# Where the group-norm statistics of a two-layer Fourier and scan kernel are taken, and the shape of its input half-steps

**Profiler page.** The page is one execution under the profiler, slowest core; times in us unless marked ns, Lnnn a source line. Parts: engine busy times, 40 slices in busy tenths (PEclk is TensorE's granted clock), DMA queues, the critical chain, the costliest instruction groups (busy, mean ns, idle before and its releaser), DMA issues.

```text
span 4437.4 us, 39805 instructions
## 1 busy us (share of the span) xinstructions
PE 3733.5 (84%) x12644; PEld 1609.7 (36%) x12644; DVE 3336.1 (75%) x4760; ACT 1753.3 (40%) x2430; POOL 409.6 (9%) x428
## 2 busy tenths in 40 slices
PE   4548689997999779987999869988899969997888
PEld 1216333333444323332444423332344424433322
DVE  3345479997888569987878759989778837898776
ACT  4543367683111157785111137778011104573000
POOL 0000000002122000001221100000312100002231
PEclk6559889998999889998999979999899979999999
DMA  9981688798999888788999998878899973456999
GB/s 336 317 322 50 213 303 282 253 315 300 351 346 353 317 318 282 254 299 285 369 344 346 342 324 278 280 264 308 317 349 353 330 240 105 125 178 233 407 411 402
DMA packets 355646, 1308.84 MB, mean 295 GB/s; under 512 B 43255, under 2 KB 45047, under 8 KB 289903
## 3 DMA queue, kind: packets, MB, share of 16 engines
q1 hardware_dynamic: 223342, 870.02, 56.9%
q10 hardware_dynamic: 132096, 436.28, 25.7%
HBM read 840.57 MB, written 465.58 MB: 294 GB/s over the span
## 4 chain that ended last, share of the span: by engine, by line
PE 54%; DVE 15%; DMA 14%; ACT 7%; issue 6%; ACTq 1%; POOL 1%; SPq 1%; DVEq 0%; POOLq 0%
PE bank L708 13%; PE bank L679 10%; PE bank L642 7%; PE bank L711 4%; DVE ring L1288 4%; PE bank L660 4%; PE bank L663 3%; DMA Z<-gate_d 3%; PE bank L562 3%; DMA ring<-in_x 3%; DMA Y<-proj_d 2%; PE bank L594 2%; PE bank L602 2%; PE bank L584 2%; DMA Y<-in_basis 2%
## 5 line engine op out<-in xcount | busy, mean ns | idle before, releaser
L708 PE MATMUL bank<-Z,wup 128*128 128x512 f32 x2048 | 984.2, 620 | 214.9 <-DVE ring L1288 115.2
L1288 DVE TENSOR_TENSOR ring<-ring,bank 128x1024 f32<-128x1024 f32 x512 | 601.6, 1216 | 303.8 <-PE bank L711 292.9
L708 PEld LDWEIGHTS bank<-Z,wup 128*128 128x128 f32 x2048 | 387.6, 195 | 696.7 <-issue 498.4
L642 PE MATMUL bank<-Z,wpool 128*128 128x512 f32 x1024 | 506.6, 618 | 106.1 <-issue 57.6
L732 ACT ACTIVATE Z<-ring 128x2048 bf16<-128x2048 f32 x256 | 488.2, 1907 | 106.0 <-ACT Z L739 56.8
L679 PE MATMUL bank<-Y,taps 128*128 128x512 f32 x1040 | 473.4, 597 | 4.4 <-ACT Y L857 4.4
L1016 DVE TENSOR_TENSOR Z<-ring 128x1024 f32<-128x1024 f32 x256 | 312.6, 1221 | 188.3 <-DMA ring<-in_x 186.1
L938 POOL TENSOR_TENSOR Y<-Y,Z 128x512 f32<-128x512 f32 x128 | 176.2, 1377 | 2972.5 <-DMA Z<-gate_d 2972.2
L562 PE MATMUL bank<-ring,wproj 128*32 128x512 f32 x2048 | 303.6, 719 | 114.3 <-DMA ring<-in_x 67.8
L642 PEld LDWEIGHTS bank<-Z,wpool 128*128 128x128 f32 x1024 | 196.6, 195 | 408.0 <-issue 333.2
L660 PE MATMUL bank<-Y,wscan 128*128 128x512 f32 x512 | 307.8, 683 | 19.4 <-ACT Y L854 19.4
(11 more groups left out here) (163 smaller groups left out, 4383.0 us busy)
## 6 DMA issues: line engine op xcount, KB each, us to landing
ring<-in_x SPq DMA_DIRECT2D x512, 1024.0 KB, 8.1
out<-ring ACTq DMA_DIRECT2D x256, 1024.0 KB, 8.9
Z<-pool_d SPq DMA_DIRECT2D x256, 512.0 KB, 4.7
pool_d<-Z SPq DMA_DIRECT2D x128, 512.0 KB, 3.8
proj_d<-Z ACTq DMA_DIRECT2D x128, 256.0 KB, 5.9
sum_d<-Z SPq DMA_DIRECT2D x128, 256.0 KB, 4.3
gate_d<-Z ACTq DMA_DIRECT2D x128, 256.0 KB, 4.0
Z<-sum_d ACTq DMA_DIRECT2D x128, 256.0 KB, 6.0
```

Source lines behind the costliest of these rows:

```text
L642: mm(dst, wpool[:, h, o * P:(o + 1) * P], pl[j % 2][:, h, :], start=h == 0, stop=False)
L708: mm(bank[:, 2 * pair[e] + m, :], wup[:, h * P:(h + 1) * P], up[p % 2][:, a:a + 512], start=True, stop=False)
L1288: tt(xv, xv, bank[:, 2 * pair:2 * pair + 2, :].rearrange("p k n -> p (k n)"), ALU.add).then_inc(s["added"], 1)
```

**Old kernel.**

| what | value |
|---|---|
| median of 3 runs | 4432.32 us (4423.78 to 4437.83) |
| the profiled execution: time, span | 4439.21 us, 4437.4 us |
| PE, DVE, ACT, POOL busy | 84%, 75%, 40%, 9% |
| granted TensorE clock, mean | 0.916 |
| DMA, mean over the span | 295 GB/s, 1308.84 MB |

**Task.**

```python
# x: [4, 256, 256, 256] f32 (batch, channel, row, column)
# layer 0: 16 mixed channels, gain on their spectrum, mixed back, residual
xp  = einsum('bchw,mc->bmhw', x, w_in)                    # m = 16
fs  = fftshift(fft2(xp, norm='ortho'))
enh = (abs(fs) + 1e-8) * gain * exp(1j * angle(fs))
x_enh = ifft2(ifftshift(enh), norm='ortho').real
x   = x + einsum('bmhw,cm->bchw', x_enh, w_out)
# layer 1: one mean and variance for each batch, 2x2 pooling, conv, four scans, gate, upsampling, residual
y = (x - mean(x, (1, 2, 3))) * rsqrt(var(x, (1, 2, 3)) + 1e-5) * gn_w + gn_b
y = y.reshape(B, C, 128, 2, 128, 2).mean(axis=(3, 5))
y, gate = split(einsum('oc,bchw->bohw', w_in1, y), 2)     # 128 channels each
y = silu(depthwise_conv3x3(y))
y = 0.5 * (bidirectional_scan_rows(y) + bidirectional_scan_columns(y))
y = einsum('oc,bchw->bohw', w_out1, y * sigmoid(gate))
out = x + resize(y, (B, C, 256, 256), 'bilinear')
```

**Modification.** The statistics steps of the next batch move out of the beginning of stage D: to the end of stage B for batch 0, and into units 50 to 61 of stage E for the others, where the Gram products follow the output products of the same unit. Their tiles have four buffers instead of two, the Gram products use PSUM banks 6 and 7, and the Fourier pieces are spread over 48 units of E instead of 64. In stage D the 12 half-steps that ran beside the statistics are spread over the second part of the layer: 32 half-steps in 36 steps instead of 20. A half-step takes eight rows of one half of the channels instead of four rows of both halves. In stage A the row of pooled sums is written to DRAM at half-step 39 as before, but read back at 47, and what uses it (`finish_gains`) runs at half-step 58 on VectorE instead of 42.

```diff
 def halves_in_layer(s):
     if s < 32:
-        return [12 + s]
-    return range(44 + 20 * (s - 32) // 36, 44 + 20 * (s - 31) // 36) if s < 68 else []
+        return [s]
+    return range(32 + 32 * (s - 32) // 36, 32 + 32 * (s - 31) // 36) if s < 68 else []
 def pieces_of(i):
-    return range(PIECES * i // 64, PIECES * (i + 1) // 64)
+    return range(PIECES * i // 48, PIECES * (i + 1) // 48) if i < 48 else ()
+FIRST_STAT = 50
+def stat_of(i):
+    return [i - FIRST_STAT] if 0 <= i - FIRST_STAT < 8 else []
...
-        xe_t = [yv(q * 1024, 1024) for q in range(2)]
-        xq_t = [yv(2048 + q * 1024, 1024) for q in range(2)]
+        xe_t = [yv(q * 1024, 1024) for q in range(4)]
+        xq_t = [yv(4096 + q * 1024, 1024) for q in range(4)]
...
# SyncE: input loads
-                        sp.dma_start(ring[:, q, :].rearrange("p (h n) -> p h n", h=2),
-                                     x[b, :, i * 1024:(i + 1) * 1024].rearrange("(h p) n -> p h n", p=P)).then_inc(s[f"x_in{q}"], 16)
+                    p, h = divmod(i, 2)
+                    sp.dma_start(ring[:, q, :], x[b, h * P:(h + 1) * P, p * 2048:(p + 1) * 2048]).then_inc(s[f"x_in{q}"], 16)
...
+            def fetch_rowb():
                 sp.wait_ge(s["rowb_out"], 16)
...
+            def start_stats(b):
+                for q in range(2):
+                    sp.wait_ge(s[f"xe_out{q}"], 128 * (b + 1))
+                if b:
+                    sp.wait_ge(s["up_rows"], 32 * (b - 1) + 24)
+            def load_stats(b, it):
+                if it >= 4:
+                    sp.wait_ge(s["st_done"], 8 * b + it - 3)
+                sp.dma_start(xe_t[it % 4], xe_d[b]...[:, it * 1024:(it + 1) * 1024])
+                for j in range(2):
+                    sp.dma_start(xq_t[it % 4][:, j * 512:(j + 1) * 512], second[2 * (it % 2) + j])
+            def store_parts(b):
+                for sem, i, src in (("part_a", 0, 0), ("part_a", 3, 0), ("part_a", 5, 0), ("part_b", 1, 1), ("part_b", 4, 1), ("part_c", 2, 2)):
+                    sp.wait_ge(s[sem], b + 1)
+                    sp.dma_start(ps_d[b, i].rearrange("m (g n) -> (m g) n", g=8), part[src]).then_inc(s["ps_out"], 16)
...
# SyncE, stage E
                             for n in pieces_of(i - 2):
                                 around_piece(other, n)
+                            if i == FIRST_STAT - 2:
+                                start_stats(other)
+                                for it in range(4):
+                                    load_stats(other, it)
+                            for it in stat_of(i - 2):
+                                if it + 4 < 8:
+                                    load_stats(other, it + 4)
                         load_upto(use_of["E", b, i] + SLOTS - 2)
                     if other is not None:
-                        for i in (62, 63):
-                            for n in pieces_of(i):
-                                around_piece(other, n)
+                        store_parts(other)
...
# TensorE
             def project(b, p):
-                src = [x_ready(pe, "A", b, 2 * p + e) for e in range(2)]
                 for h in range(2):
+                    src = x_ready(pe, "A", b, 2 * p + h)
                     for k in range(4):
-                        a = h * 1024 + k % 2 * 512
-                        last = mm(bank[32 * k:32 * k + 32, 7, :], wproj[:, h, :], src[k // 2][:, a:a + 512], start=h == 0, stop=h == 1)
+                        last = mm(bank[32 * k:32 * k + 32, 7, :], wproj[:, h, :], src[:, k * 512:(k + 1) * 512], start=h == 0, stop=h == 1)
+            def gram_step(b, it):
+                q = it % 4
+                pe.wait_ge(s[f"st_in{q}"], 48 * (2 * b + it // 4 + 1))
+                if it:
+                    pe.wait_ge(s["st_done"], 8 * b + it)
...
+                for h in range(2):
+                    px = slice(h * 512, h * 512 + 512)
+                    mm(bank[:, 6 + h, :], gram[:, :], xe_t[q][:, px], start=True, stop=False)
+                    last = mm(bank[:, 6 + h, :], twice[:, :], xq_t[q][:, px], start=False, stop=True)
+                last.then_inc(s["gram_ps"], 1)
...
# TensorE, stage E, behind the output products of unit i
                             for m in pieces_of(i):
                                 fourier(other, m)
+                            for it in stat_of(i):
+                                gram_step(other, it)
+                            if i == FIRST_STAT + 9:
+                                total(other)
...
# ScalarE, stage E
+                            if i == FIRST_STAT + 9:
+                                split_a(other)
+                            if i == FIRST_STAT + 11:
+                                split_b(other)
...
# VectorE, stage E: ahead of the adds of unit i, and behind them
+                            for it in stat_of(i - 1):
+                                stat_cross(other, it)
+                            for it in stat_of(i):
+                                stat_pool(other, it)
...
+                            if i == FIRST_STAT + 8:
+                                stat_sums(other)
+                            if i == FIRST_STAT + 10:
+                                stat_variance(other)
+                            if i == FIRST_STAT + 11:
+                                stat_norm(other)
```

More of the change, by code:

```diff
@@ L245, in build @@
         rawpool = yv(3328, 512).rearrange("p (t n) -> p t n", t=2)
-        xe_t = [yv(q * 1024, 1024) for q in range(2)]
-        xq_t = [yv(2048 + q * 1024, 1024) for q in range(2)]
-        vsum = [yv(4096 + q * 512, 512) for q in range(2)]
-        pe_t, res = yv(5120, 2048), yv(7168, 2048)
-        part = [yv(9216 + j * 1024, 1024).bitcast(BF16) for j in range(3)]
+        xe_t = [yv(q * 1024, 1024) for q in range(4)]
+        xq_t = [yv(4096 + q * 1024, 1024) for q in range(4)]
+        vsum = [yv(8192 + q * 512, 512) for q in range(2)]
+        pe_t, res = yv(9216, 2048), yv(0, 2048)
+        part = [yv(11264 + j * 1024, 1024).bitcast(BF16) for j in range(3)]
         def zv(a, n):
@@ L423, in around_piece @@
                     load_image(b, c + 4)
+            def start_stats(b):
[6 more added lines that the diff above has]
+                    sp.wait_ge(s["st_done"], 8 * b + it - 3)
+                sp.dma_start(xe_t[it % 4], xe_d[b].rearrange("m (g n) -> (m g) n", g=8)[:, it * 1024:(it + 1) * 1024])\
+                  .then_inc(s[f"st_in{it % 4}"], 16)
+                second = proj_d[b, :, :, CM:2 * CM, :].rearrange("(g q) k m n -> q k m g n", q=4)[it // 2]
+                for j in range(2):
+                    sp.dma_start(xq_t[it % 4][:, j * 512:(j + 1) * 512], second[2 * (it % 2) + j]).then_inc(s[f"st_in{it % 4}"], 16)
+            def store_parts(b):
+                for sem, i, src in (("part_a", 0, 0), ("part_a", 3, 0), ("part_a", 5, 0), ("part_b", 1, 1), ("part_b", 4, 1), ("part_c", 2, 2)):
+                    sp.wait_ge(s[sem], b + 1)
+                    sp.dma_start(ps_d[b, i].rearrange("m (g n) -> (m g) n", g=8), part[src]).then_inc(s["ps_out"], 16)
             for k, (kind, b, other) in enumerate(order):
@@ L432, in _ @@
                             move_rowb()
+                        if a == 2 * GCHUNKS + 13:
+                            fetch_rowb()
                     for q in range(2):
@@ L438, in _ @@
                         around_piece(b, i)
+                    start_stats(b)
+                    for it in range(8):
+                        load_stats(b, it)
+                    store_parts(b)
                 if kind == "D":
                     for q in range(2):
-                        sp.wait_ge(s[f"xe_out{q}"], 128 * (b + 1))
-                        sp.wait_ge(s[f"proj_out{q}"], 256 * (b + 1))
                         sp.wait_ge(s[f"pool_out{q}"], 256 * (b + 1))
[L445 to L460, removed]
                     def load_pooled(j):
@@ L477, in _ @@
                     load_pooled(1)
[L478 to L484, removed]
                     sp.wait_ge(s["ps_out"], 96 * (b + 1))
@@ L487, in _ @@
                     load_stack(1)
-                    if other is not None:
-                        for a in TAIL[2:]:
-                            half_step(other, a)
                     for step in range(STEPS):
@@ L604, in fourier, with total @@
                     last.then_inc(s["s4_ps"], 1)
+            def gram_step(b, it):
[3 more added lines that the diff above has]
+                    pe.wait_ge(s["st_done"], 8 * b + it)
+                else:
+                    pe.wait_ge(s["h2_st"], 16 * b + 16)
+                    pe.wait_ge(s["xe_st"], 16 * b + 16)
+                for h in range(2):
[3 more added lines that the diff above has]
+                last.then_inc(s["gram_ps"], 1)
+            def total(b):
+                pe.wait_ge(s["tot_in"], b + 1)
+                mm(bank[:, 6, 0:2], ones[:, :], stat[:, 0:2], start=True, stop=True).then_inc(s["tot_ps"], 1)
```

(167 more changed lines are left out.)

11 lines of the change are left out of this document (2 added, 9 removed).

**Predicted.** The prediction took the statistics stretch opening each D stage to be bound by waiting, not by an engine. Its terms, -292 + 78 + 96 + 58 - 18 = -78 us, gave 4,355 us, range 4,300 to 4,420.

**Effect.** The edit saved 1.3% of the run time.

| | before | after |
|---|---|---|
| median, us | 4433.0 (4423.78 to 4437.83, 4 runs) | 4372.42 (4369.08 to 4378.87, 4 runs) |
| ratio | 1 | 0.9866, 95% interval 0.9843 to 0.9889 |
| span of the profiled execution, us | 4437.4 | 4367.3 |
| PE, DVE busy | 84%, 75% | 85%, 76% |
| DMA, mean | 295 GB/s | 300 GB/s |

The account below looks back on a forecast made before the run.

Parts of the forecast that it names:

- The head of stage D: Start of all four D stages: the statistics stretch disappears but for an estimated 15 us, 292 us less in all.
- The half-steps that moved: Second part of the layer: the 12 half-steps moved there cost 26 us a stage, 78 us for three.
- The statistics in the output stages: Output stages with a next batch: transfers 29 us, Gram products 29 us partly hidden, 32 us a stage, 96 us.
- Batch 0's statistics: After batch 0's Fourier stage: its statistics stand alone and cost 58 us, by the last batch's stretch.
- Stage A: Stage A no longer stops for the row of pooled sums: a credit of 18 us.
- bound by waiting: Statistics stretch opening each D stage: 93 us with DVE busy 50 and PE 51, limited by waiting, not an engine.

Follow-up runs that it names:

- E3: Not a follow-up run but a stretch of the trace: stage E of the last batch, 383.7 us in the kernel before and 380.9 after.

**Why the prediction was right, and which step of it missed.**

The forecast was 4,355 us, in a range of 4,300 to 4,420; the kernel took 4372.4 us, 61 less than before where 78 were forecast.

**The head of stage D, right in size.** The prediction said that the stretch of 93 us (73 in the last batch) that opens each stage D with the statistics would vanish but for some 15 us, 292 us in all. The traces show 353.4 us before and 59.4 after, 294.0 less. The 15 us left are not an engine's work: in the chain of waits D1 begins with 12.5 us until the stores of the statistics' parts land, and 4.3 for the load that reads them back; POOL's memsets take 1 us.

**The half-steps that moved, right.** 12 of them in the second part of the layer were put at 26 us a stage, 78 in all. Beside their heads the stages D0, D1 and D2 became longer by 29, 29 and 24 us and D3 by 1.5, 83 us in all.

**The statistics in the output stages, right in sum, loose in mechanism.** 32 us a stage were forecast, 94.6 came for three. But loads and Gram products were set down as two costs of 29 us of which part hides. With the Gram products of batches 1 to 3 cut to 32 columns the kernel took 4370.9 us, no less than the changed kernel's 4372.4; with the loads cut instead 4331.3; with both 4294.7. So a stage pays nothing for the products as long as the loads are there, 14 us for the loads alone and 26 for both. The DMA engines, busy 1.01 at 371 GB/s in the last 16 units, bind first, and TensorE just behind. The price of the products was also read too low: the 32 of them take 37 us of the stretch at the head of D0, 1.2 us each and not 0.9, and 33 us in the last 16 units of the output stage. Packing the Fourier pieces into 48 units, run alone, cost 7 us in all.

**Batch 0's statistics, right by luck in part.** 58 us were forecast from the last batch's stretch, which had two buffers, and 57 measured at the end of B with four. With two buffers and all the rest of the change the same stretch took 67 us. The four buffers, to which the prediction gave no term, made up for a price that was some 9 us too low.

**Stage A, the step that missed.** The prediction credited 18 us because stage A "no longer stops for the row of pooled sums". Measured are 8 us for A0 and B0 together, without the statistics: stage A is some 10 us shorter (the first load of stage B is issued at 310.3 us and not at 320.7) and B 2 longer. In the kernel before SP issued no input load between 202.0 and 221.9 us, as it waited for the row to land. Now it does, and VectorE no longer waits 22.0 us for the row, but it waits up to 13.0 us for an input load where 4.1 was the longest, and in all 159.2 us in stage A instead of 168.8. The store of the row, 8 KB that took 26.0 us to land instead of 18.8, goes through the same queue as the input loads: issued at 197.9 us it landed at 223.9, and the load issued at 208.8 landed at 232.5, after 23.7 us, where its neighbours in the chain of waits took 11.3 and 11.1. Issuing the load behind the store took SP 6.8 us and behind the read-back 10.9, where other such issues there took 0.4. With the later row and the eight-row half-steps as the only changes the kernel took 4425.7 us against 4430.4, ratio 0.9993 with an interval from 0.9974 to 1.0012. The Trainium skill, page DMA: Bandwidth & Descriptors, section Queues, rings and completion order, says that each DMA engine takes the descriptors of a ring in order; by that rule the loads had to queue behind the row, and the trace agrees. The same page of the Trainium skill, section Rules for kernel authors, says that a strided last dimension becomes one descriptor per element; the row is such a transfer, and its 8 KB took longer to land than an input load of 1 MB, whose median is 8.2 us.

With that term at 8 the sum of the measured terms is -70 (-294 + 83 + 95 + 57 - 8, and -3 in E3), the difference of the two profiled spans, 4437.4 and 4367.3. Its distance to the 61 us of the medians is scatter: the profiled execution of before lay 6 us above its median, that of after 3 below.

**What "bound by waiting" left out.** The prediction took the statistics' place as the cause of the stretch's length. Part of the length was two buffers too few. Left in its place, with four buffers as the only change, the kernel took 4386.7 us against 4426.2, ratio 0.9921 (0.9896 to 0.9946): some 60 to 65% of the gain without moving anything. TensorE's waits for the statistics' loads of the mixed input fell from 25.4 to 12.5 us in the head of D3, and from 28.4 to 22.1 in that of D1, where half-steps of the next batch run beside it. I had expected at most 5 us a stage of this; the head of D3 fell by 21 us, the others by 6 to 9. The heads of D with two buffers in place sum to 353 and 344 us in two traces, with four buffers to 309 and 316. Moved but with two buffers, the kernel took 4391.5 us, ratio 0.9896 (0.9874 to 0.9917). With all of the change but the place of the statistics and of their half-steps it took 4385.5, ratio 0.9875 (0.9853 to 0.9897), and the whole change has 0.9866 (0.9843 to 0.9889).

**The main cause.** The gain comes from the time in which the large engines stood idle at the head of each stage D: of 93 us in D0 TensorE was busy 51 and VectorE 50, and for 26 us neither was (21 of 73 in D3). Part of it was waiting for the statistics' small loads in two buffers (TensorE 28 of 94 us in D1), part the chain of steps around them that nothing else filled. More buffers in place (0.8%, with the small parts 1.2%) or other work around the statistics (1.0%) bring about the same; both together bring 1.3%, not the sum. The move is a large exchange with a small balance: it takes 294 us from the heads and pays 83 in the layer, 95 in output stages whose transfers were nearly full, and 57 for batch 0, which has nothing beside it. What the move adds once four buffers are there, 13 us by the medians of 4385.5 and 4372.4, which were not taken side by side, and 4 us by the ratios, is not told from zero by the intervals, and stays open.

**What to carry to other kernels.**

Before moving a stretch whose engines idle, look at what the idle ends on: if it ends on loads, give them more buffers in place first, a small edit that brought six tenths of this gain. Price a move by the stage that receives the work: where its transfers are full, the bytes are paid first, and the arithmetic only once the bytes are gone. And a small scattered transfer put out of one engine's way held up the loads behind it on the same queue: moving the wait did not remove all of it.

**What the runs showed of the hardware.**

The transfers of a stage set its time at different rates. The output stage without statistics or Fourier pieces moved 389 GB/s over 381 us and the 16 bare units of the run with packed pieces 410 GB/s over 79 us, at a DMA share of 0.98 and 1.02, while the units with statistics were full (1.01) at 371 GB/s: a full share told that the DMA engines were busy, not how many bytes they moved. What makes the difference, the 2 KB runs of the mixed input or something else, was not tried. In the same 16 units the granted clock was 0.93 as changed (TensorE busy 106 of 120 us), 0.89 with the products cut (89 of 121) and 0.99 with the loads cut (97 of 103).
